# A node's own term added from its f32 projection with the first partial sums; group 7's rows stored ahead of other loads

## The diff under test

The own term is no longer taken from the f16 parts of `feat`: it is Wh (f32) times `own_w`, added where the first turned partial sums leave PSUM (a == 0), so that `wh_of` now has rows of 257 elements, with a constant in the last column. `attention_out` adds the partial sums itself, and two kinds of VectorE operations in `softmax_scale` and `residual` go. `store_x1(7)` and `load_x1T(7)` come before the loads of groups 1 to 3. The order of heads and tails around the first values is another, and `own(4)` comes one group of neighbours later.

```diff
@@ -111,7 +111,7 @@
         big16 = big[:, :, :].bitcast(F16)
 
         def wh_of(g):
-            return big[:, g, 0:GB * D].rearrange("p (b d) -> p b d", d=D)
+            return partial_of(g)[:, :, 0:D]
 
         def partial_of(g):
             return big[:, g, 0:GB * (D + 1)].rearrange("p (b d) -> p b d", d=D + 1)
@@ -189,6 +189,7 @@
         diag_b = sb("diag_b", [P, NB], F32)
         diag_e = sb("diag_e", [P, NB], F32)
         diag_w = sb("diag_w", [P, NB], F32)
+        own_w = sb("own_w", [P, NB], F32)
         minus_half = sb("minus_half", [P, GB], F32)
         tiny = sb("tiny", [P, GB], F32)
         unit_scale = sb("unit_scale", [P, GB], F32)
@@ -467,10 +468,10 @@
                 sync.wait_ge(mask_stored[i], 16 * (G * NB // 2 // 4))
             sync.wait_ge(z_done, 2 * EARLY)
             load_mgroup(1, 1)
+            store_x1(G - 1)
+            load_x1T(G - 1)
             for g in range(1, EARLY):
                 load_x1T(g)
-            store_x1(G - 1)
-            load_x1T(G - 1)
 
             for ig in range(G):
                 for q in range(GB):
@@ -654,9 +655,13 @@
                 act.wait_ge(rows_ready, a * GB + q + 1)
                 act.activation(x1_hi_of(a)[:, q, :], x1_of(a)[:, q, :], ACT.Copy, scale=NORM_SCALE).then_inc(x1_hi_ready, 1)
 
-            for q in range(GB):
+            for q in range(2):
                 x1_head(G - 2, q)
                 value_heads(q)
+            value_heads(2)
+            x1_head(G - 2, 2)
+            x1_head(G - 2, 3)
+            value_heads(3)
             value_heads(G - 4)
             value_heads(G - 3)
             for q in range(GB):
@@ -677,8 +682,7 @@
 
             def copy_wh(g):
                 dve.wait_ge(wh_done, g + 1)
-                dve.tensor_copy(wh_of(g).rearrange("p (a b) d -> p a (b d)", a=2),
-                                ps[:, 2 * (g % 2):2 * (g % 2) + 2, :]).then_inc(wh_copied, 1)
+                dve.tensor_copy(wh_of(g), ps[:, 2 * (g % 2):2 * (g % 2) + 2, :].rearrange("p a (b d) -> p (a b) d", d=D)).then_inc(wh_copied, 1)
 
             def unit_tails(g):
 
@@ -751,6 +755,9 @@
                 dve.wait_ge(diag_exp_ready, 1)
                 chain.join(chain.step(dve.scalar_tensor_tensor(out=diag_w[:, :], in0=diag_b[:, :], scalar=PROB_SCALE,
                                                                in1=diag_e[:, :], op0=ALU.add, op1=ALU.mult)))
+                dve.tensor_scalar(big[:, :, :].rearrange("p g (b d) -> p g b d", d=D + 1)[:, :, :, D],
+                                  ones[:, 0:NB].rearrange("p (g b) -> p g b", b=GB), scales[:, 1:2], None, ALU.mult)
+                chain.join(chain.step(dve.tensor_scalar(own_w[:, :], diag_w[:, :], scales[:, 0:1], None, ALU.mult)))
 
             def weight_extreme(e, op):
                 dve.wait_ge(setup_copied, 2)
@@ -838,7 +845,8 @@
                 for u in range(2):
                     to = partial_of(b)[:, 2 * h + u, :]
                     if a == 0:
-                        ins = dve.tensor_copy(to, turned_ps(u, D + 1))
+                        ins = dve.scalar_tensor_tensor(out=to, in0=to, scalar=own_w[:, bass.ds(b * GB + 2 * h + u, 1)],
+                                                       in1=turned_ps(u, D + 1), op0=ALU.mult, op1=ALU.add)
                     else:
                         ins = dve.tensor_tensor(to, to, turned_ps(u, D + 1), ALU.add)
                     ins.then_inc(turned_copied, 1)
@@ -847,21 +855,19 @@
 
                 dve.wait_ge(attn_done, t + 1)
                 for q in range(GB):
-                    dve.scalar_tensor_tensor(out=summed[:, q, 0:D + 1], in0=feat_hi_of(a)[:, q, 0:D + 1],
-                                             scalar=diag_w[:, a * GB + q:a * GB + q + 1], in1=attn_ps(q, D + 1),
-                                             op0=ALU.mult, op1=ALU.add).then_inc(attn_copied, 1)
+                    if a == 0:
+                        ins = dve.scalar_tensor_tensor(out=summed[:, q, 0:D + 1], in0=partial_of(0)[:, q, :], scalar=own_w[:, q:q + 1],
+                                                       in1=attn_ps(q, D + 1), op0=ALU.mult, op1=ALU.add)
+                    else:
+                        ins = dve.tensor_tensor(summed[:, q, 0:D + 1], partial_of(a)[:, q, :], attn_ps(q, D + 1), ALU.add)
+                    ins.then_inc(attn_copied, 1)
 
             def softmax_scale(a):
                 dve.wait_ge(attn_copied, (a + 1) * GB)
-                if a:
-                    chain.join(chain.step(dve.tensor_tensor(summed[:, :, 0:D + 1], summed[:, :, 0:D + 1], partial_of(a), ALU.add)))
                 chain.join(chain.step(dve.reciprocal(rsum[:, :], summed[:, :, D])))
                 chain.join(chain.step(dve.tensor_scalar(rsum_s[:, :], rsum[:, :], scales[:, 1:2], None, ALU.mult)))
 
             def residual(a, q):
-                chain.join(chain.step(dve.scalar_tensor_tensor(
-                    out=summed[:, q, 0:D], in0=feat_lo_of(a)[:, q, :], scalar=diag_w[:, a * GB + q:a * GB + q + 1],
-                    in1=summed[:, q, 0:D], op0=ALU.mult, op1=ALU.add)))
                 if q == 0:
                     dve.wait_ge(xres_loaded, (a + 1) * 16)
                 dve.scalar_tensor_tensor(out=summed[:, q, 0:D], in0=summed[:, q, 0:D], scalar=rsum_s[:, q:q + 1],
@@ -979,16 +985,16 @@
                     pair(a, G - 1, a == G - 2, between)
                 for n, piece in enumerate(between):
                     piece()
-                    if a == G - 1 and n in (5, 9, 13):
-                        value_tails((n - 5) // 4)
+                    if a == G - 1 and n in (7, 11, 14, 16):
+                        value_tails((7, 11, 14, 16).index(n))
                 last_direct = tiles_before(a + 1)[0] - (3 if a < G - 1 else 1)
                 attention_out(a, last_direct)
                 between = norm_work(a)
-            value_tails(3)
+            value_tails(EARLY)
             for n, piece in enumerate(between):
                 piece()
-                if n in (0, 2):
-                    value_tails(4 + n // 2)
+                if n == 2:
+                    value_tails(EARLY + 1)
             value_tails(G - 2)
             value_tails(G - 1)
 
@@ -1323,9 +1329,9 @@
                     pe.wait_ge(mgroup_loaded[b // GB % 2], 16 * (b // GB // 2 + 1))
                 pe.wait_ge(blend_ready, b - GB + 1)
                 if b == GB:
-                    add_neighbours(b, range(0, 1))
+                    add_neighbours(b, range(0, 2))
                     own(b)
-                    add_neighbours(b, range(1, G // 2))
+                    add_neighbours(b, range(2, G // 2))
                 else:
                     add_neighbours(b, range(G // 2))
                 if b + 1 < NB:
```

## The program it belongs to

```python
def L0(h, adj, W):                       # attention over neighbours by cosine similarity
    Wh = h @ W.T                         # 4096 x 256
    norms = jnp.linalg.norm(Wh, axis=1, keepdims=True)
    sim = Wh @ Wh.T / (norms * norms.T + EPS)
    mask = (adj > 0) | jnp.eye(N, dtype=bool)      # a node always sees itself
    alpha = jax.nn.softmax(jnp.where(mask, sim, -jnp.inf), axis=1)
    return alpha @ Wh

def L1(x, adj, W_self, b_self, W_nb, b_nb, W_comb, b_comb):
    mask = (adj > 0).astype(x.dtype)
    deg = jnp.sum(mask, axis=1, keepdims=True)
    agg = mask @ x / jnp.maximum(deg, 1.0)
    combined = jnp.concatenate([x @ W_self + b_self, agg @ W_nb + b_nb], axis=-1)
    return jax.nn.relu(combined @ W_comb + b_comb)

x = layernorm(x + L0(x, adj, L0_gnn_W))
x = layernorm(x + L1(x, adj, ...))
```

## Baseline

| | us |
|---|---|
| median of 3 runs (916.45 to 917.02) | 916.51 |
| the profiled execution | 916.87 |
| its span | 915.1 |
| TensorE busy, of the span | 883.4 (97%) |
| VectorE busy | 610.7 (67%) |
| ScalarE busy | 390.4 (43%) |
| `mgroup<-mask_spill` DMA, 2048 KB, issue to landing, median | 8.2 |
| `x1h_dram<-big` DMA, 256 KB, issue to landing, median | 5.0 |
| granted TensorE clock, mean, as a share of full | 0.994 |

### Profiler output for the unedited kernel

How to read it: one execution, slowest core, us unless ns; L and a number is a source line. 1 busy time by engine, 2 the same in 40 slices (tenths; PEclk the granted TensorE clock), 3 DMA queues, 4 the chain that set the end, 5 groups by cost and what they waited for, 6 DMA issues and landing times.

```text
span 915.1 us, 20896 instructions
## 1 busy us (share of the span) xinstructions
PE 883.4 (97%) x7151; PEld 711.8 (78%) x7151; DVE 610.7 (67%) x1302; ACT 390.4 (43%) x661; POOL 64.9 (7%) x175
## 2 busy tenths in 40 slices
PE   7989999999999999999999999999889999999997
PEld 6867777777777777777777777767778888888886
DVE  3787777888766887678768978898915333333333
ACT  4855665656556566556565656554310000000000
POOL 2300000000000000000000000011101000000000
PEclk9999999999999999999999999999999999999999
DMA  8226455465554645575558569664651223202200
GB/s 236 100 82 173 130 164 149 132 186 145 169 146 139 202 144 161 156 186 170 156 153 216 150 188 275 181 164 110 188 112 49 102 99 111 110 25 104 110 19 18
DMA packets 143213, 128.29 MB, mean 140 GB/s; under 512 B 64225, under 2 KB 120834, under 8 KB 142114
## 3 DMA queue, kind: packets, MB, share of 16 engines
q1 hardware_dynamic: 143058, 127.20, 48.0%
q0 software_dynamic: 80, 0.13, 0.1%
HBM read 95.83 MB, written 25.18 MB: 132 GB/s over the span
## 4 chain that ended last, share of the span: by engine, by line
issue 87%; POOL 5%; PE 4%; DMA 2%; DVE 1%; POOLq 1%; SPq 0%; ACT 0%; DVEq 0%
POOL rstd L526 3%; PE ps L1055 2%; DMA feat<-xT 2%; POOL var_eps L524 1%; PE ps L1067 1%; PE ps L1110 0%; PE ps L1137 0%; POOLq L525 0%; SPq L331 0%; DVE work L688 0%; POOLq L523 0%; DVE work L800 0%; ACT prob_hi L592 0%; DVE big L680 0%; DVE mix_extremes L757 0%
## 5 line engine op out<-in xcount | busy, mean ns | idle before, releaser
L1159 PE MATMUL ps<-feat,prob_hi 128*128 128x257 f16 (+1 forms) x1024 | 279.9, 273 | 0.5
L1161 PE MATMUL ps<-feat,prob_lo 128*128 128x257 f16 (+1 forms) x1024 | 279.5, 273 | 0.0
L1160 PE MATMUL ps<-feat,prob_hi 128*128 128x256 f16 (+1 forms) x1024 | 278.9, 272 | 0.0
L1292 PE MATMUL ps<-big,mgroup 128*128 128x257 f16 x1024 | 226.2, 273 | 0.0
L1293 PE MATMUL ps<-big,mgroup 128*128 128x256 f16 x1024 | 226.2, 273 | 0.0
L832 DVE SCALAR_TENSOR_TENSOR prob_lo<-work,prob_hi 128x512 f16<-128x512 f32 x256 | 176.0, 687 | 74.9 <-ACT prob_hi L592 72.4
L592 ACT ACTIVATE prob_hi<-work 128x512 f16<-128x512 f32 x256 | 154.7, 625 | 102.8 <-DVE work L825 48.7
L585 ACT ACTIVATE work<-ps 128x512 f32<-128x512 f32 (+2 forms) x144 | 79.2, 555 | 131.8 <-PE ps L1089 114.3
L597 ACT ACTIVATE mask<-work 128x1024 fp8e4<-128x1024 f32 x128 | 133.6, 1043 | 0.0
L1160 PEld LDWEIGHTS ps<-feat,prob_hi 128*128 128x128 f16 x1024 | 100.2, 98 | 25.2
L1159 PEld LDWEIGHTS ps<-feat,prob_hi 128*128 128x128 f16 x1024 | 100.0, 98 | 25.5 <-DVE prob_lo L832 1.5
(11 more groups left out here) (120 smaller groups left out, 817.5 us busy)
## 6 DMA issues: line engine op xcount, KB each, us to landing
adj_sb<-adjT SPq DMA_DIRECT2D x128, 512.0 KB, 3.9
mask_spill<-mask SPq DMA_DIRECT2D x128, 128.0 KB, 2.7
mgroup<-mask_spill SPq DMA_DIRECT2D x8, 2048.0 KB, 8.2
xres<-x SPq DMA_DIRECT2D x8, 512.0 KB, 5.2
x1h_dram<-big SPq DMA_DIRECT2D x16, 256.0 KB, 5.0
out<-rows SPq DMA_DIRECT2D x32, 128.0 KB, 1.7
feat<-xT SPq DMA_DIRECT2D x7, 512.0 KB, 6.3
norm_bc<-norm_row_dram SPq DMA_DIRECT2D x8, 256.0 KB, 4.8
```

The lines of the kernel that those rows point to most:

```text
L1159: pe.matmul(acc(D + 1), prob_hi[:, s, cols], feat_hi_of(g)[:, r, 0:D + 1], start=start, stop=False)
L1160: pe.matmul(acc(D), prob_hi[:, s, cols], feat_lo_of(g)[:, r, :], start=False, stop=False)
L1161: return pe.matmul(acc(D + 1), prob_lo[:, s, cols], feat_hi_of(g)[:, r, 0:D + 1], start=False, stop=stop)
L1292: pe.matmul(agg_ps(q, D + 1), lhsT, z_hi_of(g)[:, r, 0:D + 1], start=(jb == 0), stop=False)
```

## On the chip

The edit saved 1.6% of the run time.

| | before | after |
|---|---|---|
| median, us (6 runs each) | 916.48 (914.1 to 917.02) | 900.81 (900.57 to 902.2) |
| span of the profiled execution, us | 915.1 | 898.8 |
| VectorE busy, us | 610.7 | 588.0 |
| TensorE busy, us | 883.4 | 877.6 |

The ratio of the times is 0.9837, with a 95% interval of 0.9824 to 0.9849: 15.7 us less, where 8.2 us less had been forecast.

What follows compares the result with a forecast made beforehand. TensorE, busy 883.4 of 915.1 us, was taken as the bound, so only its idle time near the change counts. Terms 3.5 + 2.9 + 1.5 + 0.9 + 0.3 - 0.9 = 8.2 us gave 908.3 us, range 905.5 to 912.5.

Steps and rivals of the forecast that it cites:

- The step that failed: Attention stage: about 16 us less VectorE work wins perhaps 0.3 us, as TensorE hardly waits there.
- The first values: Last part, four TensorE waits for value tails (4.4 us): less group 6 norm work and closer tails take back 3.5 us.
- The transposed rows: Last part, group 7: the wait for its transposed rows goes, 2.9 us, and the slower clock behind it, 1.5 us.
- earlier rows: Group 7's rows are finished 3.1 us earlier by their own shorter norm work; one reason for the 2.9 us.
- the freed queue: Group 7's store no longer stands behind six transposing loads; the other reason for the 2.9 us.
- The later own(4): Last part: it hides eight matmuls, winning 0.9 us of TensorE's 1.0 us wait for an own term on VectorE.
- The cost of group 0: Group 0: slower reads of Wh with 257-element rows and a scaled add in place of a copy cost 0.9 us.

## Afterwards

### Why the prediction was right in its direction and too small

**Main cause.** The kernel went from 916.48 to 900.81 us because TensorE, busy 97% of the span, won in three places: 5.4 us in the attention stage where one group gives over to the next, 5.0 us at the first values, and 4.6 us at group 7's transposed rows, of which 3.0 us are the wait and 1.6 us the slower clock behind it, by the lead of one trace over the other. The first two come from less work on VectorE (the second also from its new order), the third from the order of DMAs on SyncE's queue.

**The step that failed: "about 16 us less of VectorE work in the attention stage wins almost nothing, perhaps 0.3 us, as TensorE hardly waits there".** It won 5.4 us, for 16.7 us less of VectorE work (449.2 to 432.6 us from the fifth tile to the first values). Shown by putting VectorE's work back: with the removed addition (groups 1 to 5) and the low part (groups 0 to 5) both back the kernel took 904.89 us, and with `attention_out` slower as well (0.478 instead of 0.418 us each) 906.29 us, 5.5 us more than the kernel after; the trace of that run wins nothing in the attention stage (564.1 us, as before the change, against 558.7 us). The premise was wrong already in the trace of before: in this stage it lists 7.1 us of TensorE waiting for VectorE's masks. VectorE had 20% of idle time there, but mostly in the pairs and little in the four diagonal tiles at each group's start, where the norm work of the last group and the masks of the next are in one queue. There, at group 3, the next mask came 3.0 us behind the one ahead of it, and 1.45 us after the change. The idle column of the trace also hides short gaps: a matmul is drawn 0.27 us long while the next starts 0.11 us behind it, so a gap of up to 0.16 us shows as busy, and one that is listed is 0.16 us longer than listed. The listed waits of TensorE on VectorE in the stage fell only by 2.7 us, from 7.1 to 4.4.

**What kept the gain from being larger.** VectorE after the change waits 6.1 us in six waits for the rows of x that the residual adds, 0.5 us before. Those rows are loaded only once the group before has used the buffer and SyncE has come to that load, so the saved time is partly spent standing. At group 3 the lead of TensorE grew by 1.3 us and, after VectorE had stood 1.77 us, fell again by 0.75 us. It fits that the addition put back alone, 6.1 us of work, cost only 1.6 us, the low part alone 1.3 us, and both together 4.1 us (in the traces of the attention stage 1.2, 1.0 and 4.4 us), with 5.1, 2.4 and 5.5 us of the standing gone. A part of what the two cost together can be that the low part took 0.06 us longer each time in that run. That an earlier load would win more was not tried.

**The first values, forecast 3.5 us, was 5.0 us.** The mechanism held: VectorE's turn of one pair of tails and norm work was 4.15 us against 2.6 us of matmuls. All four waits went. About 2.3 us of it are the new places of heads and tails: with the old ones back the kernel took 903.49 us, two waits, 1.9 us in all, returned, and this stretch was 2.3 us longer. The other 2.7 us are left for the shorter norm work, by subtraction. The size was too small: 3.5 of 4.4 us of listed waits were taken back, where all went, and start to start they are 5.0 us.

**The transposed rows, forecast 2.9 + 1.5 us, were 3.0 + 1.6 us: right.** With the six other loads put ahead again the kernel took 905.09 us, 4.3 us more; the wait of 2.7 us returned, and behind it the granted clock of 0.87 over 13 us, with 0.50 from 667.5 to 670.8 us, that is, 1.2 instead of 2.4 GHz. The kernel after and the five other kernels derived from it have neither the wait nor the slower clock there. The prediction named two reasons, earlier rows and the freed queue; this run shows that earlier rows do not do it without the queue. VectorE had finished the rows by 650 us in both orders, but with the loads ahead the store was issued only at 658.58 us. Whether the new order is enough with the old, later rows was not run.

**The later own(4) (the own term of block 4), forecast 0.9 us, won nothing.** The wait of 1.0 us is there before and after. TensorE waits in `own(6)` for the read of own(4)'s result, and VectorE comes to that only behind the outputs of four blocks, 3.38 us each, whatever the place of own(4): it reads it at 689.37 us, and TensorE goes on at 690.00.

```profile
675.45 0.48 DVE L1009 SCALAR_TENSOR_TENSOR summed<-ps,mix_scales,bias_bc 128x256 f32<-128x256 f32 x1 [1.05 <-PE ps L1266]
...
689.37 0.48 DVE L1009 SCALAR_TENSOR_TENSOR summed<-ps,mix_scales,bias_bc 128x256 f32<-128x256 f32 x1
```

```profile
690.00 0.27 PE L1264 MATMUL ps<-mixw_hi,unitT_hi 128*128 128x256 f16 x1 [1.00 <-DVE summed L1009]
```

(VectorE first, then TensorE, in the kernel after. The wait follows from the trace and was not tested by a run of its own.)

**The cost of group 0, forecast 0.9 us, was 0.4 us and lay elsewhere.** The 0.9 us for slower reads and the scaled add were worked out from no row. What did cost is what computes the new weights: two VectorE operations that were not there before,

```profile
61.95 0.26 DVE L758 TENSOR_SCALAR big<-ones,scales 128x32 f32<-128x32 f32 x1
62.10 0.23 DVE L760 TENSOR_SCALAR own_w<-diag_w,scales 128x32 f32<-128x32 f32 x1
```

move the next operation by 0.42 us, and TensorE waits that much longer for the first mask behind them, before the change and after:

```profile
66.48 0.63 PE L1153 MATMUL ps<-ident,work 128*128 128x128 f32 x4 [0.88 <-DVE work L800]
```

```profile
65.19 0.63 PE L1159 MATMUL ps<-ident,work 128*128 128x128 f32 x4 [1.30 <-DVE work L807]
```

The scaled add in place of a copy did take more, 0.477 against 0.42 us, 28 times, but in the pairs of group 0, where VectorE has room: the lead is 1.29 us at their start and 1.25 us in group 1. The first operation of the split of Wh took 0.748 us from rows of 257 elements and 0.750 us before. The Trainium skill, "VectorE: DVE Perf Modes", section "What auto-detection actually checks", says that an operation with one source takes the doubled rate in SBUF if the outermost non-unit dimensions are both even or equal. With rows of 257 elements that dimension is 4, which is even, and the traces agree: 0.75 us for the 1024 elements before and after, against 1.285 us for the operation with two sources that follows. That this cost and the later own(4) were forecast at -0.9 and +0.9 us, and neither came as told, leaves the sum nearly untouched: there the prediction was lucky.

**What is open.** At the first tile of group 0, at 55 to 57 us, the kernel after leads by 1.7 us in the profiles, and the cost above takes 0.4 us of it back; this is the 1.3 us ahead of the three main terms. The change did not win these 1.7 us as far as the traces show: 0.6 us of it is an earlier start behind the input loads, which moves by up to 0.8 us among the runs derived from the kernel after, and most of the rest is a stretch at 50 to 54 us with a granted clock of 0.66 in the profile of before and 1.00 after. One of the six derived runs, the one with the old order of heads and tails, has that stretch too (0.68), and there the lead at that tile is -0.1 us. How often either kernel has it was not measured, nor how much of the 15.7 us between the medians it is. It does not touch the three main terms, which are differences within the later stages.

### What to carry to other kernels

An engine that is 67% busy can still set the pace where two of its tasks meet. Look at the lead of one trace over the other, instruction by instruction, and at the first tiles of a new group, before calling its work free; and when work is taken out, ask for which transfer the engine will now be too early. On a queue that issues DMAs in order, put the transfer that is awaited soonest first: here six transposing loads ahead of two stores of 256 KB had them issued 9.2 us later, which cost 4.3 us.

### What the runs showed of the hardware that was not expected

- A transposing load takes the issuing queue about 1.30 us each when nothing holds it, so six take about 7.8 us, and one behind the 2 MB load took 6.56 us. A plain DMA of 512 KB took 0.37 to 0.51 us to issue, the one of 2 MB 0.44 us.
- The same `scalar_tensor_tensor` over 128x256 with an f16 and an f32 source took 0.419 us with a constant as its scalar and 0.479 us with a scalar from memory; over 128x257 with PSUM as a source, a plain `tensor_tensor` took 0.418 us and the scaled add 0.478 us. For 1028 elements, the plain one (1.224 us) and the one with a constant scalar (1.222 us) are the same.
- One wait of 2.9 us of TensorE cost another 1.6 us through the clock behind it: 82 matmuls in 10.51 us before the change, 111 in 11.99 us after.
